# A six-layer perceiver kernel on one core: a new order of loads and of the first stages, gating by halves, output folds of four heads, float32r shift rows, and experts in blocks of 128 rows

## The chip, the cores and the metric

The kernel runs on one core of a Trainium2 chip. The metric is device microseconds of an execution, smaller is better. The version before took 286.87 us in the median of three runs, 286.35 to 287.42.

## The reference

A latent array x of 64 rows and 256 columns goes through six residual layers, each `x = x + layer(layernorm(x))`. I call them a to f, as the kernel does.

- a: cross-attention of x to the first 64 rows of the context, 16 heads of 16, with a causal mask.
- b: layernorm with gamma and beta, a projection to 1024 columns, a gate: the first 512 columns times their sigmoid and a softmax of `-dt`, times the second 512 and their sigmoid (clipped at 15), and a projection back to 256.
- c: a mixture of eight experts with a router, plus two low-rank paths.
- d: attention of 16 heads to all 6272 context rows of 64 columns. Keys are rotated. The weight chains are folded ahead of the scores: `x_qk` from `W_qr` and `W_kr`, and the output weights `x_wo`, each head's product of `w_kc_kv` with its slice of `Wo`.
- e: causal self-attention with 32 heads of 8 and position slopes.
- f: 32 experts of 96 inner columns, the eight largest router values of each row:

```
h = silu(x @ wg) * (x @ wu)
acc = acc + h @ wd * w_e[:, None]
```

Everything is float32 at the interface.

## The kernel before, in words

One core is used. Each engine has its own list of instructions, written by hand, and the lists meet in semaphores that are counted up: `ev("name")` is such a semaphore, `wait_ge` waits until it has reached a count, and `loaded(engine, name)` waits for all loads of a name. No planner orders anything: the order of the work is the order of the text in each engine's block, and of two things on one engine the later one waits for the earlier one even if it could run.

**SP** issues every load (`load`, L365) in one queue: x, constants, the context twice, weights of a, the whole context `ctx_sb` and its rotation table `rope_sb`, three small loads named b (`dt_row`, broadcast to all rows, `columns`, `temp`), then the weights of a, of the key folds (`x_wqr`, `x_wkr`), of b and, behind a wait for the table, of c and d. Those of e and f come much later. `f_down` is one load.

**TensorE** begins with products of constant bf16 data (`keep_warm(n, b)`, L1119, the counts are in the table `W`, L178), which keep its clock up. `turn_x` (L1122) transposes the norm of a stage, `mask_scores` (L1133) writes the mask into the score bank, `small_attention` (L1139) is the attention of a and e. `fold_keys(n)` (L1180, matmuls of L1186) makes a quarter of `x_qk`; 0 and 1 stand behind stage a, 2 behind b's projection (L1224), 3 behind b's output product (L1233). In d, `turn_keys(n)` (L1282) transposes four tiles of keys at a time, `first_queries` (L1356), `wide_part` (L1365) and `last_queries` (L1392) make the queries of eight heads. `fold_output(n)` (L1334) makes the output weights of two heads, each product twice, once for either half of the partitions. Three folds stand ahead of d's turn, five among the first maxima. `max_scores` (L1422) makes scores for the row maxima, `max_row` (L1429) turns the maxima to a row that is added to the scores, `scores_begin` (L1438), `scores_end` (L1444) and `weigh` (L1452) are the attention, in three units of 20, 29 and 49 tiles. In f, `gate_up(u)` (L1593) takes four experts, `turn_mid(u)` (L1603) transposes two blocks of 96 columns (two experts each, one in either half of the rows) and `down(u)` (L1610) multiplies them by `l1_down`, whose contraction has the 96 rows of an expert.

**ScalarE** does the exponentials (L638), `x_qk` copies (L521), and in d copies the turned keys (`keys_high` L547, `keys_twice` L554), the queries (`queries_back` L567, `queries_high` L574) and the folds (`output_weights` L560), in a fixed order. **VectorE** does norms (`norm`, L679 to L685; `norm_b`, L690 to L698), the softmax of a and e (L778 to L787), the rotation's second half (`rope_sin` L709, `rope_sum` L720), the low parts of the keys (`keys_low` L903), the maxima (L964) and the residual adds (L804, L824, L855). In `softmax("a")` it waits for the loads b and takes the minimum of dt (L790) ahead of a's output. **GpSimd (POOL)** does the power of each norm (`norm_scale`, L431), the cosine half of the rotation in one instruction (L442), and adds up probabilities (L461).

## Time and profile before

| | |
|---|---|
| median of three runs | 286.87 us |
| the profiled execution | 286.08 us |
| its span | 284.1 us |
| TensorE busy | 264.1 us, 93% of the span |
| VectorE busy | 172.2 us, 61% |
| ScalarE busy | 100.8 us, 35% |
| GpSimd busy | 88.0 us, 31% |
| chain that ended last | PE 62%, DMA 15%, DVE 14%, SP queue 5%, ACT 2% |

The profiled execution is one run under the profiler; its own time has 2.0 us around the span. A busy TensorE is not one at its peak: the products of constant data count as busy, and a matmul's end is modelled. In the rows, PE is TensorE, PEld its weight loads, DVE VectorE, ACT ScalarE. A float32 product stands in the trace as two records, a float32r or bf16 product as one. The chain follows the last instruction back to what released it, step by step.

### The profile page before, as it was taken

To read this page: it belongs to the slowest core of one execution; us is meant where nothing else is said; L and a number is where in the kernel's file an instruction comes from. 1 tells how busy PE (TensorE), PEld (TensorE's weight loads), DVE (VectorE), ACT (ScalarE), POOL (GpSimd) and SP (SyncE) were. 2 spreads that over 40 slices of the span, in tenths; PEclk is the share of its full clock that TensorE was granted. 3 is DMA by queue.
4 is the path that set the end of the run, shared out by engine and by line. 5 is a ranking of instruction groups with operands and counts; after the bars stand their busy time and mean duration, and the time that the engine had idled before them with its cause. 6 is when DMAs were issued, how large, how long until landed. Compare 5 with 4: busy or idle time off the path is not lost.

```text
span 284.1 us, 3935 instructions
## 1 busy us (share of the span) xinstructions
PE 264.1 (93%) x1488; PEld 148.4 (52%) x1488; DVE 172.2 (61%) x365; ACT 100.8 (35%) x187; POOL 88.0 (31%) x75
## 2 busy tenths in 40 slices
PE   6989899899889999999999988999999998999993
PEld 2437654578667456544556643464544445344441
DVE  1456965356788485875888883543755666755322
ACT  1051153475513533434333442554425510023110
POOL 1072000000001874868667685433333000000000
PEclk9599999999799999999999999999999998899999
DMA  6999999800000000079990000000000034000000
GB/s 164 410 338 415 428 426 415 338 3 1 2 0 2 0 0 0 3 296 403 269 204 2 0 0 0 2 1 0 2 1 0 0 124 181 2 0 2 0 0 12
DMA packets 5042, 31.61 MB, mean 111 GB/s; under 512 B 1088, under 2 KB 1536, under 8 KB 3264
## 3 DMA queue, kind: packets, MB, share of 16 engines
q1 hardware_dynamic: 5024, 31.36, 30.2%
q8 instruction: 12, 0.20, 0.3%
q14 instruction: 6, 0.05, 0.1%
HBM read 31.29 MB, written 0.07 MB: 110 GB/s over the span
## 4 chain that ended last, share of the span: by engine, by line
PE 62%; DMA 15%; DVE 14%; SPq 5%; ACT 2%; issue 1%; POOL 0%; DVEq 0%
PE ps L1452 16%; DMA x_wo<-x_wo 11%; PE ps L1438 8%; DVE key_max L964 7%; PE ps L1422 7%; PE ps L1444 6%; SPq L365 5%; DMA rope_sb<-rope 4%; PE ps L1593 3%; PE ps L1610 3%; PE ps L1334 2%; PE ps L1119 2%; PE ps L1473 2%; PE ps L1392 1%; PE ps L1282 1%
## 5 line engine op out<-in xcount | busy, mean ns | idle before, releaser
L461 POOL TENSOR_TENSOR den_pool<-den_pool,probs 128x512 f32<-128x512 f32 x53 | 68.8, 1299 | 48.1 <-ACT probs L638 43.9
L638 ACT ACTIVATE probs<-ps 128x512 f32<-128x512 f32 x98 | 54.1, 600 | 74.9 <-PE ps L1444 72.9
L964 DVE TENSOR_REDUCE key_max<-ps 128x1 f32<-128x484 f32 (+2 forms) x104 | 61.2, 652 | 19.3 <-PE ps L1422 19.2
L1452 PE MATMUL ps<-probs,kv 128*64 128x512 f32 x196 | 48.8, 605 | 0.9 <-ACT probs L638 0.9
L1422 PE MATMUL ps<-keys,q_hh 128*128 128x484 f32 (+2 forms) x104 | 40.3, 424 | 3.5 <-DVE key_max L964 3.2
L1438 PE MATMUL ps<-q_hh,keys 128*128 128x512 f32 x98 | 40.6, 419 | 0.2 <-ACT probs L638 0.2
L1444 PE MATMUL ps<-q_lm,keys 66*128 66x512 f32 x98 | 38.4, 395 | 0.0
L981 DVE TENSOR_TENSOR ps<-ps,probs 128x512 f32<-128x512 f32 x34 | 23.8, 700 | 21.0 <-ACT probs L638 19.0
L1422 PEld LDWEIGHTS ps<-keys,q_hh 128*128 128x128 f32 x104 | 19.0, 189 | 19.6 <-DVE key_max L964 17.4
L1438 PEld LDWEIGHTS ps<-q_hh,keys 128*128 128x128 f32 x98 | 18.4, 188 | 19.2 <-issue 13.2
L1119 PE MATMUL ps<-warm_data 128*128 128x512 bf16 x93 | 26.0, 409 | 1.1 <-DVE warm_data L811 1.1
L431 POOL TENSOR_TENSOR vec<-vec,cst 64x1 f32<-64x1 f32 (+1 forms) x6 | 3.4, 570 | 72.2 <-DVE vec L681 68.1
L1452 PEld LDWEIGHTS ps<-probs,kv 128*64 128x64 f32 x196 | 11.8, 135 | 22.0 <-ACT probs L638 11.4
L1444 PEld LDWEIGHTS ps<-q_lm,keys 66*128 66x128 f32 x98 | 18.5, 189 | 2.6 <-issue 0.4
L1119 PEld LDWEIGHTS ps<-warm_data 128*128 128x128 bf16 x93 | 8.6, 105 | 13.3 <-issue 6.8
L903 DVE TENSOR_TENSOR keys<-ps,keys 64x512 fp32r<-64x512 f32 (+1 forms) x13 | 8.4, 653 | 8.1 <-ACT keys L547 7.9
L1593 PE MATMUL ps<-l_gu,xT 128*64 128x384 f32 x64 | 11.9, 497 | 0.0
L1108 DVE COPY f_midT<-ps 96x256 f32<-96x256 f32 x8 | 3.4, 420 | 12.3 <-PE ps L1603 12.3
L442 POOL TENSOR_TENSOR kv<-ctx_sb,rope_sb 128x3136 f32<-128x3136 f32 x1 | 6.1, 6132 | 10.9 <-DVE sc_a L782 10.9
L547 ACT ACTIVATE keys<-ps 66x512 fp32r<-66x512 f32 (+1 forms) x13 | 7.3, 561 | 5.9 <-PE ps L1282 5.9
L1610 PE MATMUL ps<-l_down,f_midT 96*64 96x256 f32 x64 | 8.4, 382 | 1.0 <-DVE f_midT L1108 1.0
L1334 PE MATMUL ps<-x_wo,x_kckv 128*64 128x256 f32 x64 | 8.3, 390 | 0.8 <-DMA x_wo<-x_wo 0.8
...
## 6 DMA issues: line engine op xcount, KB each, us to landing
...
```

The costliest lines, as they stand in the source:

```text
L365: sp.dma_start(dst, src).then_inc(ev("ld_" + name), 16)
L461: pool.tensor_tensor(acc, acc, probs[:, (UNIT_BASE[u] + t) % PROBS, :], ALU.add).then_inc(ev(done), 1)
L638: act.activation(probs[:, n % PROBS, :], bank(SCORE_BANK[n % 3], GQ), ACT.Exp).then_inc(ev("probs"), 1)
L964: dve.tensor_reduce(key_max[:, UNIT_GROUP[u], j, k:k + 1], bank(MAX_BANK[n % 3], b - a), AX, ALU.max).then_inc(ev("key_max"), 1)
L981: dve.tensor_tensor(dst, acc, probs[:, (UNIT_BASE[u] + t) % PROBS, :], ALU.add).then_inc(ev(done), 1)
L1119: pe.matmul(bank(b), warm_data[:, :], warm_data[:, :].unsqueeze(1).broadcast_to([P, BANK // P, P]), start=True, stop=True)
L1422: pe.matmul(bank(MAX_BANK[n % 3], b - a), q_hh[:, g * GQ + j * P:g * GQ + (j + 1) * P], keys[:, a:b], start=True, stop=True).then_inc(ev(" ...
L1438: pe.matmul(bank(SCORE_BANK[n % 3], GQ), keys[:, at_k:at_k + P], q_hh[:, g * GQ:(g + 1) * GQ], start=True, stop=False)
L1444: pe.matmul(bank(SCORE_BANK[n % 3], GQ), keys1[0:L + 2, at_k:at_k + P], low_queries(u)[0:L + 2, :], start=False, stop=True).then_inc(ev("s ...
L1452: pe.matmul(bank(ACC_BANK[u], GQ, rows=slice((t % 2) * L, (t % 2) * L + L)), kv[:, UNIT_FIRST[u] + t, 0:L], probs[:, (UNIT_BASE[u] + t) % ...
L1593: ins = pe.matmul(bank(2 + u % 2, 4 * F_I, rows=slice(e * S, e * S + S)), xT[:, d, 0, :], l1_gu[:, d, 2 * u + e, :], start=(d == 0), stop= ...
L1610: ins = pe.matmul(bank(0, D, rows=slice(e * S, e * S + S)), f_midT[:, u % 2, j, e * S:e * S + S], l1_down[:, 4 * u + 2 * j + e, :], start= ...
```

## The change

- Loads: `a_wq` third, the context for a in one load, context and table in two parts each (tiles 0 to 24 and 25 to 48) with `a_wo` between them, b's weights ahead of those of the key folds; `f_down` in six loads, so that four experts' 96 rows fill three blocks of 128.
- Stage a: TensorE does the mask and the turn first, then keys, queries and values; ScalarE scales the queries; the softmax of a and e keeps its scores in PSUM; VectorE's wait for b and the minimum of dt come after the softmax, ahead of the residual add. POOL rotates in two parts as the loads land.
- Stage b: projection in two halves in two banks, each gate's clip and sigmoid by halves; key folds 0 and 1 behind the projection, 2 and 3 behind the output product.
- Rotation sums of the second part after c's activations; key turns wait for the part they need.
- Output folds: four heads each, every product once, in banks 4, 6, 1, 2; ScalarE copies each fold in four pieces of 64 rows. Folds 0 and 1 stand in d among the key turns, 2 and 3 among the first maxima.
- Shift rows: the maxima's halves stand behind 64 zero columns, in float32r, with a float32r identity.
- Stage f: two steps of gates at a time in four banks, turns and down products on three blocks of 128 rows.
- Other counts of `keep_warm`.

The diff, cut to its core:

```diff
-FOLD_BANK = (2, 3, 2, 1, 2, 1, 0, 4)
-FOLDS_EARLY = 3
+FOLD_BANK = (4, 6, 1, 2)
+FOLD_OPS = 4
...
-W = dict(start=11, xT=3, d_xT=3, a_softmax=8, a_probs=2, a_o=2, a_oT=2, b_norm=4, b_gate=2, c_norm=6,
- max=0, q_high=5, d_norm=2, max_row=1, e_norm=5, e_xT=2, e_softmax=14, e_probs=1, e_o=2, e_oT=2, f_norm=11)
...
+W = dict(start=9, xT=3, a_xT=2, a_softmax=8, a_probs=2, a_o=2, a_oT=2, b_norm=16, b_gate=1, c_norm=2,
+ max=0, q_high=5, d_norm=5, max_row=1, e_norm=16, e_xT=2, e_softmax=14, e_probs=1, e_o=2, e_oT=2, f_norm=11)
...
     load("cst", cst[:, :], dram["cst"])
-    load("actx", a_ctx[:, 0, :], dram["ctx_t"])
-    load("actx", a_ctx[:, 1, :], dram["ctx_t"])
+    load("awq", a_wq[:, :, :], dram["a_wq"])
+    load("actx", a_ctx[:, :, :], dram["ctx_t"].unsqueeze(1).broadcast_to([L, 2, S]))
     load("awkv", a_wkv[:, :], dram["a_wkv"])
-    load("awq", a_wq[:, :, :], dram["a_wq"])
-    load("ctx", ctx_sb[:, :, :], dram["ctx"])
-    load("rope", rope_sb[:, :, :, :], dram["rope"])
+    for part, at_t in enumerate(ROPE_TILES):
+        load(f"ctx{part}", ctx_sb[:, at_t, :], dram["ctx"][:, at_t, :])
+        load(f"rope{part}", rope_sb[:, :, at_t, :], dram["rope"][:, :, at_t, :])
+        if part == 0:
+            load("awo", a_wo[:, :, :], dram["a_wo"])
     load("b", dt_row[:, :], dram["dt"].partition_broadcast(P))
     load("b", columns, dram["columns"])
     load("b", temp, dram["temp"].partition_broadcast(P))
-    load("awo", a_wo[:, :, :], dram["a_wo"])
+    load("bw", b_win[:, :, :], dram["b_win"])
+    load("bw", b_wout[:, :, :], dram["b_wout"])
     load("wr", x_wqr[:, :, :], dram["x_wqr"])
     load("wr", x_wkr[:, :, :], dram["x_wkr"])
-    load("bw", b_win[:, :, :], dram["b_win"])
-    load("bw", b_wout[:, :, :], dram["b_wout"])
...
-    load("fdown", l1_down[:, :, :], dram["f_down"])
+    experts = dram["f_down"].rearrange("f (n k e) d -> f k n e d", k=4, e=2)
+    blocks = l1_down[:, :, :, :].rearrange("p (n c) e d -> p c n e d", c=F_CH)
+    for k in range(4):
+        row = 0
+        while row < F_I:
+            at_r = k * F_I + row
+            n = min(F_I - row, P - at_r % P)
+            load("fdown", blocks[at_r % P:at_r % P + n, at_r // P, :, :, :], experts[row:row + n, k, :, :, :])
+            row += n
...
+    for part, at_t in enumerate(ROPE_TILES):
+        n = at_t.stop - at_t.start
+        loaded(pool, f"ctx{part}")
+        loaded(pool, f"rope{part}")
...
+    loaded(act, "cst")
+    act.activation(ident_r[:, :], ident, ACT.Copy).then_inc(ev("ident_r"), 1)
+    act.wait_ge(ev("a_q_psum"), 1)
+    act.activation(qT, bank(3, DC * S).rearrange("p (c s) -> p c s", c=DC), ACT.Copy,
+                   scale=att["a"]["scale"]).then_inc(ev("a_q"), 1)
...
+    for half in range(2):
+        hs = slice(4 * half, 4 * half + 4)
+        act.wait_ge(ev("b_clipped"), half + 1)
+        act.activation(b_sig[:, hs, :], b_clip[:, hs, :], ACT.Sigmoid).then_inc(ev("b_sigmoid"), 1)
...
-        act.activation(x_wo[:, 2 * n:2 * n + 2, :], bank(FOLD_BANK[n]).rearrange("p (h d) -> p h d", h=2),
-                       ACT.Copy).then_inc(ev("wo_fold"), 1)
+        heads = x_wo[:, 4 * n:4 * n + 4, :].rearrange("p (c e) d -> p c e d", e=2)
+        for e in range(2):
+            src = bank(FOLD_BANK[n], rows=slice(e * L, e * L + L)).rearrange("p (c d) -> p c d", c=2)
+            for half in range(2):
+                act.activation(heads[half * L:half * L + L, :, e, :], src, ACT.Copy).then_inc(ev("wo_fold"), 1)
...
     keys_twice(1)
-    for n in range(2, 4):
+    for n in range(2, 5):
         keys_high(n)
         keys_twice(n)
-    for n in range(FOLDS_EARLY):
-        output_weights(n)
-    for n in range(4, 6):
+        if n == 3:
+            queries_back(0)
+    keys_high(5)
+    queries_back(1)
+    keys_twice(5)
+    keys_high(6)
+    keys_twice(6)
+    output_weights(0)
+    keys_high(7)
+    keys_twice(7)
+    output_weights(1)
+    for n in range(8, KGROUPS):
         keys_high(n)
         keys_twice(n)
-    queries_back(0)
-    keys_high(6)
-    queries_back(1)
-    keys_twice(6)
-    for n in range(7, 10):
-        keys_high(n)
-        keys_twice(n)
-    queries_high(0)
-    for n in range(10, KGROUPS):
-        keys_high(n)
-        keys_twice(n)
+        if n == 8:
+            queries_high(0)
     queries_back(2)
-    output_weights(3)
+    output_weights(2)
     act.wait_ge(ev("qwide_psum"), 1)
...
-    output_weights(4)
-    output_weights(5)
+    output_weights(3)
     act.preload_act_table(ACT.Exp)
-    output_weights(6)
-    output_weights(7)
...
-        capped = [mark(dve.tensor_tensor(sc[:, hs, :], scores[:, hs, :], cap, ALU.min)) for hs in halves]
+        capped = [mark(dve.tensor_tensor(scores[:, hs, :], scores[:, hs, :], cap, ALU.min)) for hs in halves]
...
-            link(dve, dve.tensor_reduce(row_max[:, hs], sc[:, hs, :], AX, ALU.max))
-            dve.tensor_tensor(sc[:, hs, :], sc[:, hs, :], each(row_max, hs),
+            link(dve, dve.tensor_reduce(row_max[:, hs], scores[:, hs, :], AX, ALU.max))
+            dve.tensor_tensor(sc[:, hs, :], scores[:, hs, :], each(row_max, hs),
...
-        if t == "a":
-            loaded(dve, "b")
-            dve.tensor_reduce(dt_min, dt_row[:, :], AX, ALU.min).then_inc(ev("dt_min"), 1)
-            dve.reciprocal(temp_inv, temp).then_inc(ev("temp_inv"), 1)
...
+    turned_twice("a")
     loaded(dve, "cst")
     for c in range(DC):
         key_blocks("a", c)
     value_blocks("a")
-    turned_twice("a")
-    queries("a")
     softmax("a")
+    loaded(dve, "b")
+    dve.tensor_reduce(dt_min, dt_row[:, :], AX, ALU.min).then_inc(ev("dt_min"), 1)
+    dve.reciprocal(temp_inv, temp).then_inc(ev("temp_inv"), 1)
...
+    rope_sin(0, 0)
+    rope_sin(0, 1)
...
+    dve.wait_ge(ev("b_proj"), 2)
+    dve.tensor_scalar(b_clip[:, 4:8, :], gate, -15.0, 15.0, ALU.max, ALU.min).then_inc(ev("b_clipped"), 1)
...
-    rope_sum(0, 0)
-    rope_sum(0, 1)
+    rope_sin(1, 0)
+    rope_sin(1, 1)
     dve.wait_ge(ev("b_out"), 1)
...
-    rope_sum(1, 0)
+    rope_sum(0, 0)
...
-    rope_sum(1, 1)
+    rope_sum(0, 1)
...
+    rope_sum(1, 0)
+    rope_sum(1, 1)
...
     turned_twice("d", 5)
-    for n in range(4, 7):
-        keys_low(n)
+    keys_low(4)
     rotate(0)
+    keys_low(5)
+    keys_low(6)
+    rotate(1)
     keys_low(7)
-    rotate(1)
     keys_low(8)
-    keys_low(9)
     dve.wait_ge(ev("q_high"), 1)
     dve.tensor_copy(q_hh[L:2 * L, 0:GQ], q_hh[0:L, 0:GQ].bitcast(F32)).then_inc(ev("q_high_twice"), 1)
     queries_low(0, q_lm0[0:L, :])
-    for n in range(10, KGROUPS):
+    for n in range(9, KGROUPS):
         keys_low(n)
...
     keep_warm(W["start"], 7)
+    loaded(pe, "cst")
+    mask_scores("a")
+    turn_x("a", nrm, "a", warm=(W["a_xT"], 7))
     loaded(pe, "actx")
     loaded(pe, "awkv")
     for c in range(DC):
         ins = pe.matmul(bank(1, S, c * S), a_wkv[:, c * P:(c + 1) * P], a_ctx[:, 0, :],
                         start=True, stop=True)
     ins.then_inc(ev("a_k_psum"), 1)
-    pe.matmul(bank(2, D), a_ctx[:, :, :].rearrange("p e s -> p (e s)"), a_wkv[:, D:2 * D],
-              start=True, stop=True).then_inc(ev("a_v_psum"), 1)
-    loaded(pe, "cst")
-    turn_x("a", nrm, "a")
-    mask_scores("a")
...
+    pe.matmul(bank(2, D), a_ctx[:, :, :].rearrange("p e s -> p (e s)"), a_wkv[:, D:2 * D],
+              start=True, stop=True).then_inc(ev("a_v_psum"), 1)
     small_attention("a")
-    fold_keys(0)
-    fold_keys(1)
...
-    fold_keys(2)
+    for half in range(2):
+        for e in range(B_INNER // P):
+            at_e = half * B_INNER + e * P
+            for d in range(DC):
+                ins = pe.matmul(bank(1 + half, S, e * S), b_win[:, d, at_e:at_e + P], xT[:, d, 0, :],
+                                start=(d == 0), stop=(d == DC - 1))
+        ins.then_inc(ev("b_proj"), 1)
+    fold_keys(0)
+    fold_keys(1)
...
+    fold_keys(2)
     pe.wait_ge(ev("qk_fold"), 1)
     fold_keys(3)
     keep_warm(W["c_norm"], 1)
...
+        pe.wait_ge(ev("roped"), 2 if 4 * n + 4 <= ROPE_TILES[0].stop else 4)
...
-        for h in range(2):
-            for half in range(2):
-                ins = pe.matmul(bank(FOLD_BANK[n], D, h * D, rows=slice(half * L, half * L + L)),
-                                x_kckv[:, 2 * n + h, :], x_wo[:, 2 * n + h, :], start=True, stop=True)
+        for c in range(2):
+            for e in range(2):
+                h = 4 * n + 2 * c + e
+                ins = pe.matmul(bank(FOLD_BANK[n], D, c * D, rows=slice(e * L, e * L + L)),
+                                x_kckv[:, h, :], x_wo[:, h, :], start=True, stop=True)
...
-    loaded(pe, "wo")
-    for n in range(FOLDS_EARLY):
-        fold_output(n)
...
-    turn_keys(4)
-    turn_keys(5)
...
     first_queries(QHK_BANK[0], range(0, GH // 2)).then_inc(ev("qhk_psum"), 1)
+    turn_keys(4)
+    loaded(pe, "kcq")
+    wide_part(0)
+    first_queries(QHK_BANK[1], range(GH // 2, GH)).then_inc(ev("qhk_psum"), 1)
+    turn_keys(5)
+    wide_part(1)
     turn_keys(6)
-    first_queries(QHK_BANK[1], range(GH // 2, GH)).then_inc(ev("qhk_psum"), 1)
-    turn_keys(7)
-    loaded(pe, "kcq")
-    pe.wait_ge(ev("wo_fold"), FOLDS_EARLY)
-    wide_part(0)
-    wide_part(1)
-    turn_keys(8)
+    loaded(pe, "wo")
+    fold_output(0)
     pe.wait_ge(ev("q_roped"), 2)
     last_queries(0, range(0, GH // 2))
-    turn_keys(9)
+    turn_keys(7)
+    fold_output(1)
+    turn_keys(8)
     pe.wait_ge(ev("q_roped"), 4)
     last_queries(0, range(GH // 2, GH)).then_inc(ev("q_psum"), 1)
+    turn_keys(9)
     turn_keys(10)
     turn_keys(11)
-    keep_warm(W["q_high"], 6)
+    pe.wait_ge(ev("wo_fold"), 2 * FOLD_OPS)
+    keep_warm(W["q_high"], 7)
...
-            ins = pe.matmul(bank(SHIFT_BANK, P, j * P, rows=slice(L, L + 2)), q_max_split[:, j, :].bitcast(F32),
-                            ident, start=True, stop=True)
+            ins = pe.matmul(bank(SHIFT_BANK, P, j * P, rows=slice(0, L + 2)), q_max_pad[:, 2 * j:2 * j + L + 2],
+                            ident_r[:, :], start=True, stop=True)
...
-            fold_output(3)
+            fold_output(2)
...
-        elif m < 2 * GH + 3:
+        elif m == 2 * GH + 1:
             pe.wait_ge(ev("q_low"), 1)
-            fold_output(m - 2 * GH + 3)
+            fold_output(3)
...
     pe.wait_ge(ev("q_wide"), 2)
-    fold_output(6)
     max_row(0)
-    pe.wait_ge(ev("wo_fold"), FOLDS_EARLY + 3)
     for t in range(3):
+        pe.wait_ge(ev("wo_fold"), min(3 + t, 4) * FOLD_OPS)
         scores_begin(0, t)
-    fold_output(7)
     pe.wait_ge(ev("q_shift"), 1)
...
+        if u >= 4:
+            pe.wait_ge(ev("f_mid"), 2 * u - 6)
...
+    def turn_mid(n):
+        if n >= 2:
+            pe.wait_ge(ev("f_midT"), n - 1)
+        pe.wait_ge(ev("f_mid"), 4 * n + 4)
+        for c in range(F_CH):
+            ins = pe.transpose(bank(6 + n % 2, P, c * P), f_mid[:, n % 2, c * P:(c + 1) * P], ident)
...
+    def down(n):
+        pe.wait_ge(ev("f_midT"), n + 1)
+        for c in range(F_CH):
             for e in range(2):
-                ins = pe.matmul(bank(0, D, rows=slice(e * S, e * S + S)), f_midT[:, u % 2, j, e * S:e * S + S],
-                                l1_down[:, 4 * u + 2 * j + e, :], start=(u + j == 0),
...
+                ins = pe.matmul(bank(0, D, rows=slice(e * S, e * S + S)), f_midT[:, n % 2, c, e * S:e * S + S],
+                                l1_down[:, F_CH * n + c, e, :], start=(n + c == 0),
+                                stop=(n == F_PAIRS - 1 and c == F_CH - 1))
...
     gate_up(0)
-    for u in range(F_STEPS):
-        if u + 1 < F_STEPS:
-            gate_up(u + 1)
-        if u:
-            down(u - 1)
-        turn_mid(u)
-    down(F_STEPS - 1)
+    gate_up(1)
+    for n in range(F_PAIRS):
+        if n + 1 < F_PAIRS:
+            gate_up(2 * n + 2)
+            gate_up(2 * n + 3)
+        turn_mid(n)
+        if n:
+            down(n - 1)
+    down(F_PAIRS - 1)
```

## Rows read from the trace of the kernel before

**Rows 1.** The page, TensorE's granted clock in 40 slices of the span, in tenths.
```profile
PEclk9599999999799999999999999999999998899999
```

**Rows 2.** Timeline of VectorE, stages a and b: start us, us, engine, line, operation.
```profile
18.38 0.69 DVE L790 TENSOR_REDUCE vec<-dt_row 128x1 f32<-128x512 f32 x1 [1.29 <-DMA vec<-temp]
...
21.21 0.42 DVE L824 TENSOR_TENSOR res<-ps,res 64x256 f32<-64x256 f32 x1 [1.17 <-PE ps L1176]
...
23.34 0.40 DVE L696 TENSOR_SCALAR nrm<-res,vec 64x256 f32<-64x256 f32 x1 [0.81 <-POOL vec L431]
```

**Rows 3.** Timeline of TensorE, stages b and c, same columns.
```profile
21.55 2.64 PE L1186 MATMUL ps<-x_wkr,x_wqr 64*96 64x64 f32 x32 [0.38 <-DMA x_wkr<-x_wkr]
...
25.09 0.33 PE L1129 MATMUL ps<-cst,nrm 64*128 64x64 f32 x2
...
26.21 3.75 PE L1224 MATMUL ps<-xT,b_win 128*128 128x64 f32 x32
...
32.87 1.94 PE L1233 MATMUL ps<-b_wout,b_z 128*64 128x256 f32 x8 [0.88 <-DVE b_z L851]
...
37.65 0.33 PE L1129 MATMUL ps<-cst,nrm 64*128 64x64 f32 x2
```

**Rows 4.** Timeline of all engines, stage d up to the first maxima.
```profile
56.95 2.87 PE L1334 MATMUL ps<-x_wo,x_kckv 128*64 128x256 f32 x24 [0.85 <-DMA x_wo<-x_wo]
...
57.62 0.40 DVE L685 TENSOR_SCALAR nrm<-res,vec 64x256 f32<-64x256 f32 x1
...
61.45 1.90 PE L1356 MATMUL ps<-xT,x_wq 128*128 128x64 f32 x16
...
65.79 2.85 PE L1365 MATMUL ps<-qhk,x_kcq 128*96 128x64 f32 x32
...
76.96 0.58 PE L1422 MATMUL ps<-keys,q_hh 128*128 128x512 f32 x1
```

**Rows 5.** The chain that ended last, among the first maxima: start us, us, what.
```profile
91.94 1.01 PE ps L1334 x8
...
94.97 1.03 PE ps L1429 x8
```

**Rows 6.** Timeline of TensorE ahead of stage e.
```profile
235.46 1.24 PE L1119 MATMUL ps<-warm_data 128*128 128x512 bf16 x5
237.52 0.33 PE L1129 MATMUL ps<-cst,nrm 64*128 64x64 f32 x2 [0.82 <-DVE nrm L685]
```

**Rows 7.** The chain that ended last, stage f.
```profile
257.39 0.47 PE ps L1577 x4
...
263.91 1.44 PE ps L1593 x8
265.35 0.86 PE ps L1610 x8
...
280.80 0.43 DVE res L804
```

**Rows 8.** Groups by line and shape, key and fold copies: busy us, mean ns.
```profile
L903 DVE TENSOR_TENSOR keys<-ps,keys 64x512 fp32r<-64x512 f32 x12 | 8.1, 683 | 6.6 <-ACT keys L547 6.5
...
L554 ACT ACTIVATE keys<-keys 64x512 fp32r<-64x512 f32 x12 | 7.4, 628 | 0.3
L547 ACT ACTIVATE keys<-ps 66x512 fp32r<-66x512 f32 x12 | 7.0, 585 | 4.7 <-PE ps L1282 4.7
```

**Rows 9.** Timeline of ScalarE, four exponentials in a row.
```profile
225.19 2.07 ACT L638 ACTIVATE probs<-ps 128x512 f32<-128x512 f32 x4 [1.87 <-PE ps L1444]
```

**Rows 10.** Busy time of two stretches: PE, PEld, DVE, ACT, POOL, clock, DMA.
```profile
71.00:72.50 1.50, 0.28 (x3) 0.01 (x1) 1.44 (x5) 1.15 (x2) 0.00 (x0) 1.00 0.00 0
73.00:76.00 3.00, 3.00 (x22) 2.62 (x21) 1.68 (x4) 1.15 (x2) 0.00 (x0) 0.50 0.02 5
```

**Rows 11.** Groups by line and shape, VectorE's reductions from SBUF and from PSUM.
```profile
L964 DVE TENSOR_REDUCE key_max<-ps 128x1 f32<-128x512 f32 x20 | 12.3, 683 | 2.2 <-PE ps L1422 2.1
...
L781 DVE TENSOR_REDUCE vec<-sc_e 128x8 f32<-128x512 f32 x2 | 1.4, 677 | 0.0
```

126 lines of the change are left out of this document (51 added, 75 removed).

## The prediction

> **What bounds the kernel now.** I read the page first: by the chain that ended last TensorE carries most of the span, with a DMA share that ends where the output weights land. The clock row of the page [rows 1] shows the granted clock below full in the slice from 7 us, in the one from 71 and in those from 234. Then the timelines, engine by engine, along the stages. The first stage ends when VectorE adds its output to the residual at 21.21; VectorE had waited before for the last of the three small loads named b, and took the minimum of dt at 18.38 [rows 2]. TensorE turns the second stage's norm at 25.09, though it was ready at 23.74 [rows 2, 3]: two key folds stood ahead, and they waited for their weights until 21.55. In the fourth stage (d) the norm is ready at 58.02, but TensorE is in three output folds that waited for x_wo until 56.95; the first queries start at 61.45 and the first score maxima at 76.96 [rows 4]. From there to 98 VectorE's maxima and single folds alternate [rows 5], the long attention follows, then stages e and f, TensorE's again [rows 6, 7].
>
> A sum is made against the profiled execution, 286.08 us (span 284.1), which is 0.8 below the median of the runs shown; I carry the differences to that median, 286.87.
>
> **Stage a and b.** The first loads, the mask product and the turn are reordered, the key blocks wait less, ScalarE scales the queries, ScalarE makes a float32r identity before it (one copy, covered by the wait for the loads). All this ends in the same residual add, and ahead of it now stands VectorE's wait for b with the minimum of dt. Behind that wait on VectorE is everything of b's norm, and TensorE waits for that. On SP b's loads have moved past a_wo (256 KB more ahead of them) while one small load less and an earlier a_wq fill the start; I let them land as before. Then minimum and reciprocal (0.69 and some 0.1) put the add at 19.1 or, with the quicker start, 18.8. The bounds are 18.0 (0.8 earlier) and 21.2 (no gain at all). The norm takes 2.53 from the add (21.21 to 23.74) [rows 2], so the turn comes at 21.4, the projection 1.12 later and lasts 3.75 [rows 3]: done at 26.3. The gating by halves hides behind what TensorE does next: folds 0 and 1 now follow the projection, 2.64, one warm product, then the output product of 1.94, and folds 2 and 3, half of the 2.64 and a tail each, 1.5: 34.4 for the turn of c with two warm products [rows 3], against 37.65. Before, TensorE idled 2.9 between projection and output product with one fold in it. So **c starts 3.2 earlier** if the clock holds. POOL's rotation in two halves, and VectorE's halves of it behind the gates, lie beside this: what waits on them are the key turns, ten microseconds on.
>
> **The norm d to the first maxima.** The folds' wait for x_wo is gone, so TensorE turns d at once: N, the norm's end, moves from 58.02 to 54.8. What follows is longer. The copy of xT now stands behind a key subtraction (0.683 [rows 8]) on VectorE, so queries start at N+1.2. First queries 1.90 [rows 4], a key turn, half of the 2.85 for the wide part [rows 4], queries again, a key turn; then ScalarE has a key copy ahead of the query copy and TensorE waits some 1.2; wide part, key turn: N+10.3. From there ScalarE's queue sets the pace: three pairs of key copies (0.585 and 0.628) [rows 8], the query copy and **two output folds of four copies each**. Before, eight copies of 128x512 did all folds; now sixteen of 64x512. Four independent activations in a row take 2.07 [rows 9], so two folds cost 4.1 (bounds: 0 if ScalarE idles there anyway, 4.7 at 0.585 a copy, as the key copies of that width; I take 2.07 since the copies depend on nothing). That is 3.6+0.6+4.1, N+18.9 with the small gaps. VectorE's duplicate, low half and next key subtraction (three steps of 0.6 to 0.7, as the last in [rows 8]), one more key turn and five warm products give the first maxima at N+22.4, that is 77.2 against 76.96: **+0.2**. TensorE's new wait for eight fold copies comes just there and is met; behind it are the warm products alone.
>
> **The clock.** Before, TensorE sat idle for most of 71.0 to 72.5 and the granted clock fell to 1.2 GHz from 73 to 76 [rows 10]. The change opens two such holes: stage a's own output product should end at 16 to 18 (21.2, less the 1.3 that VectorE waited for b, less 2 to 4 for the slice of [rows 1] at half clock), the sixteen warm products after it take 3.4 to 3.9, and the turn of b comes at 21.4; and before the first maxima TensorE waits for ScalarE for most of N+16 to N+21. I take both as falls of 3.3 us, the three of the row and a little at its edges: the first makes the projection 1.65 longer, the second the last key turn, the warm products and the first maxima about 1.5. Bounds: 0 and, if one falls twice, 5. **+3.15**.
>
> **The maxima.** Five folds stood between or behind the maxima, two are left. One of those gone lay between two maxima and one ahead of the first scores, 1.01 each on the chain; the shift row costs 1.03 with 8 records [rows 5] and now 4: 0.4 to 0.6 less, bounds 0 and 0.6, since float32r with 128 columns stands nowhere in the trace. **-2.2** once and **-1.0** for the two later shift rows. The scores' waits for fold copies 12 and 16 are met: ScalarE is idle there but for the query copies.
>
> **Stage e.** Sixteen warm products for five. The five end 0.82 before the turn at 237.52 [rows 6]; eleven more at 0.21 to 0.25 (1.24 for five, with the tail of the last) move it 1.35 later. In return the clock should not fall at 240, which lets the scores overlap: -0.4. **+0.95** (0.3 to 1.6). The softmax keeps its scores in PSUM: four operations of 128x512 on the path. A reduction from SBUF takes 677, one from PSUM 683 [rows 11], so this costs nothing.
> The Trainium skill, "VectorE: DVE Perf Modes", section on the TRN2 errata, speaks against it: 120 fixed cycles from PSUM against 58 from SBUF. By that the sum would be 0.26 higher (4 x 62 cycles); the two rows differ from the rule, and I go by them.
>
> **Stage f.** Before, from 257.86 to 280.80, TensorE did eight gate products (1.44 with the switch) and eight down products (0.86) in cycles of 2.66, with single waits at the start and at the end [rows 7]. Now a pair of gates is followed by three turns and twelve down records for sixteen (128 rows instead of 96). The cycle leaves 0.36 for two turns and 0.14 of switch in the gates, an estimate. Gates 8 x 1.44 less 4 x 0.14 (half of them follow a gate) = 11.0, downs 8 x 0.86 x 12/16 = 5.2, turns 4 x 0.45: 17.9 against 22.9; the wait for the first activation falls away, as four banks let the gates run on, and so do the two waits at the end. **-5.0** (bounds -4.4 with every switch, -5.9 with none). Six loads instead of one for f_down cost SP five more issues near 125 us; behind them is only the late gate load, which waits until 230. POOL's memset of the shift row lies in its idle time between c and d.
>
> **Sum:** +0.2 + 3.15 - 2.2 - 1.0 + 0.95 - 5.0 = -3.9; 286.87 - 3.9 = 283.0.
>
> **Rivals.** *The clock holds* in both holes: -7.05, 279.8. For it: the first hole closes if stage a's product comes at 18, and the warm products of stages a and e are as many as fill a hole; against it: the second hole is longer than the one ahead of the fall at 73. Chance 0.25. *The fold copies are hidden*: ScalarE idles more in d than I count, and two folds cost nothing: 4.1 less, 278.9. For it: ScalarE is busy for 35% of the span; against it: in my schedule its queue has no gap from N+10.3. Chance 0.12. *The split loads land late*: the two extra loads ahead of b each hold it as the tiny last load did, whose wait was 1.29 [rows 2]: 2.6 on top, 285.6, which is within 0.5%. Chance 0.10.
> The Trainium skill, "DMA: Bandwidth & Descriptors", section on one DMA's anatomy, gives about 2.0 us fixed for a DMA (measured on the gpsimd path); by that it would be 4.0 and 287.0. No run here shows it for this queue.
> *Slower*: the clock stays at 1.2 GHz from b's first hole through the many waits up to the maxima. A stretch of TensorE work at that clock costs half its length; from -7.05 it takes 8.5 to reach +0.5%, that is 17 us of such work between 19 and 85. From there it decides; 20 us give 289.8. Before, three or four slices show such a clock [rows 1], never for so long in one piece. Chance 0.08.
>
> **Numbers.** The forecast keeps 0.45, with its own spread of 280.5 to 286. A measurement of this kernel can tell about 0.5% (1.4 us) from no change. Faster: forecast, clock and hidden copies, 0.82, less 0.01 for the forecast's upper end: 0.81. Same: the late loads and that end, 0.11. Slower 0.08. The range 278.0 to 286.5 leaves out the slow case, the hidden copies with a clock that holds as well, and the lower end of the clock rival: 0.18.
>
> **What would show it.** Right: the turn of c near 34 to 36; the first maxima no earlier than 76, with ScalarE in fold copies just ahead of the query copy; one score row product of four records; stage f in 17.5 to 18.5 from the router's product to the last add; the turn of e 1.3 later after its mask products. Wrong: first maxima at 73 or before (copies hidden), a full granted clock through 19 to 85, the residual add of a at 16 or at 21, or stage f over 20.

## The result, and the profile after

The changed kernel takes 0.9852 of the time before, with a 95% interval of 0.9822 to 0.9882: of 286.87 us that is 282.6, and 283.0 was forecast (range 278.0 to 286.5). Both kernels have executions more than 1.5% above their fastest (12 of 22 after, with TensorE's clock down for longer than in the others, 6 of 22 before); the ratio leaves these out, while over all runs the medians are level, 286.86 after and 286.90 before.

The profile below is of an execution of the changed kernel of 281.54 us, with a span of 279.4 (before: 286.08 and 284.1). Its clock row on the page, in 40 slices, answers to [rows 1]:

```profile
PEclk9999999999889899999999999999999999999999
```

The slice at 7 us and those from 234 are full now; the dips lie between 70 and 98. From here on every line is read against its counterpart of before. First TensorE and VectorE (timelines) in stages a and b, as [rows 2, 3]:

```profile
16.57 1.08 PE L1197 MATMUL ps<-a_wo,oT 128*64 128x256 f32 x4
17.58 3.63 PE L1140 MATMUL ps<-warm_data 128*128 128x512 bf16 x16
21.33 0.34 PE L1150 MATMUL ps<-cst,nrm 64*128 64x64 f32 x2
...
22.45 3.76 PE L1245 MATMUL ps<-xT,b_win 128*128 128x64 f32 x32
...
29.03 1.94 PE L1255 MATMUL ps<-b_wout,b_z 128*64 128x256 f32 x8
...
34.01 0.34 PE L1150 MATMUL ps<-cst,nrm 64*128 64x64 f32 x2
```

```profile
18.09 0.69 DVE L836 TENSOR_REDUCE vec<-dt_row 128x1 f32<-128x512 f32 x1 [1.57 <-DMA vec<-temp]
...
18.76 0.40 DVE L839 TENSOR_TENSOR res<-ps,res 64x256 f32<-64x256 f32 x1
```

VectorE still waits for the tiny last load of b, 1.57, and its landing has hardly moved (18.09 for 18.38). But the residual add now follows 0.67 after the start of that minimum and no longer stands at 21.21, since stage a's output is there. The turn of b has no hole ahead of it; the turn of c comes 3.64 earlier than before.

Stage d, TensorE, then ScalarE (timelines), as [rows 4]:

```profile
54.45 0.33 PE L1150 MATMUL ps<-cst,nrm 64*128 64x64 f32 x2 [0.90 <-DVE nrm L705]
...
73.68 0.60 PE L1306 MATMUL ps<-cst,kv 128*66 128x128 f32 x4 [3.00 <-DVE keys L919]
75.99 1.03 PE L1306 MATMUL ps<-cst,kv 128*66 128x128 f32 x4 [1.71 <-DVE keys L919]
76.82 2.15 PE L1140 MATMUL ps<-warm_data 128*128 128x512 bf16 x5
78.59 0.61 PE L1442 MATMUL ps<-keys,q_hh 128*128 128x512 f32 x1
```

```profile
66.17 2.42 ACT L585 ACTIVATE x_wo<-ps 64x512 f32<-64x512 f32 x4
...
69.78 2.42 ACT L585 ACTIVATE x_wo<-ps 64x512 f32<-64x512 f32 x4
72.22 0.59 ACT L568 ACTIVATE keys<-ps 66x512 fp32r<-66x512 f32 x1
...
73.38 0.57 ACT L598 ACTIVATE q_hh<-ps 64x512 fp32r<-64x512 f32 x1
```

And VectorE's key subtraction between the two:

```profile
72.85 0.69 DVE L919 TENSOR_TENSOR keys<-ps,keys 64x512 fp32r<-64x512 f32 x1 [2.92 <-ACT keys L568]
```

The norm of d ends at 54.39 (53.99 and 0.40 for its last step) where it ended at 58.02. The first maxima, though, come at 78.59, where they came at 76.96. What lies between has grown from 18.94 to 24.20. TensorE waits for VectorE's key subtraction; that waits 2.92 for the key copy of 72.22, and this one stands in ScalarE's queue behind two times four fold copies, without a gap from 65.0 on. So the wait that the row names (DVE keys) is not the cause: one has to go on to what the named instruction itself waited for. Behind the idle time the granted clock is down as well. By windows (length, then busy time of PE, PEld, DVE, ACT and POOL, then the granted clock, DMA share and GB/s):

```profile
75.50:79.00 3.50, 3.01 (x10) 1.72 (x11) 1.63 (x3) 1.93 (x4) 0.29 (x1) 0.55 0.00 0
92.00:98.00 6.00, 3.95 (x19) 2.63 (x19) 3.54 (x9) 4.63 (x7) 4.86 (x5) 0.81 0.01 3
```

The second of them is the end of the maxima, as [rows 5]:

```profile
95.88 0.68 PE L1451 MATMUL ps<-ident_r,q_max_pad 128*66 128x128 f32 x4 [2.05 <-DVE q_max_pad L1011]
96.36 1.59 PE L1460 MATMUL ps<-q_hh,keys 128*128 128x512 f32 x3
97.75 0.63 PE L1466 MATMUL ps<-q_lm,keys 66*128 66x512 f32 x1
```

The fold that used to fill TensorE's wait for the maxima is gone, TensorE idles 2.05, and the shift row and the first score products run at the lower level. Stages e and f, as [rows 6, 7]:

```profile
238.02 0.33 PE L1150 MATMUL ps<-cst,nrm 64*128 64x64 f32 x2
...
257.28 0.60 PE L1597 MATMUL ps<-f_wr,xT 128*128 128x32 f32 x4
...
273.24 2.81 PE L1630 MATMUL ps<-l_down,f_midT 128*64 128x256 f32 x24
```

The last down product ends at 276.05 (280.75 before). TensorE has no idle time in f any more; before, it waited 0.51 ahead of each of the last two down products.

Put together, each stretch from one mark to the next (before, after), in one execution of each kernel. The marks behind the first maxima in TensorE's timeline of before:

```profile
97.84 0.50 PE L1444 MATMUL ps<-q_lm,keys 66*128 66x512 f32 x1
...
231.76 1.95 PE L1473 MATMUL ps<-x_wo,ctx_un 128*64 128x256 f32 x16
...
257.25 0.60 PE L1577 MATMUL ps<-f_wr,xT 128*128 128x32 f32 x4
...
279.67 1.08 PE L1610 MATMUL ps<-l_down,f_midT 96*64 96x256 f32 x8 [0.51 <-DVE f_midT L1108]
```

| stretch | before | after | difference | forecast |
|---|---|---|---|---|
| start to the end of the norm of d | 58.02 | 54.39 | -3.63 | -3.2 + 1.65 |
| to the first maxima | 18.94 | 24.20 | +5.26 | +3.4 + 1.5 |
| to the first scores' second product | 20.88 | 19.16 | -1.72 | -2.2 |
| to the output product of d's last unit | 133.92 | 133.02 | -0.90 | -1.0 |
| to the router's product of f | 25.49 | 26.51 | +1.02 | +0.95 |
| to the last down product's end | 23.50 | 18.77 | -4.73 | -5.0 |

The third mark stands at 97.84 and 97.75, the fourth at 231.76 and 230.77, the router's product at 257.25 and 257.28. So up to the router's product the two kernels are level. All 4.7 us between the two spans is stage f; what a to c win, d and the added constant products ahead of e give back.

### The profile page after: what moved, and what is told of

Its sections match the earlier page's. It is cut to its first block, busy times and chain, and to the rows that moved or that the text cites. A ratio compares the mean times of both kernels' runs of the same rounds, so it can differ in the third digit from the quotient of the medians.

```text
span 287.5 us, 3870 instructions
## 1 busy us (share of the span) xinstructions
PE 266.9 (93%) x1445; PEld 153.4 (53%) x1445; DVE 171.3 (60%) x361; ACT 106.5 (37%) x198; POOL 88.1 (31%) x77
## 4 chain that ended last, share of the span: by engine, by line
PE 75%; DVE 13%; ACT 4%; DMA 3%; SPq 2%; issue 1%; POOL 0%; DVEq 0%
PE ps L1474 17%; PE ps L1442 8%; PE ps L1460 8%; DVE key_max L980 6%; PE ps L1466 6%; PE ps L1140 4%; PE ps L1612 4%; DMA vec<-temp 3%; PE ps L1288 2%; SPq L369 2%; PE ps L1371 2%; PE ps L1630 2%; PE ps L1495 2%; PE ps L1380 2%; PE ps L1207 2%; ACT x_wo L585 2%
## 5 line engine op out<-in xcount | busy, mean ns | idle before, releaser
L980 DVE TENSOR_REDUCE key_max<-ps 128x1 f32<-128x484 f32 (+2 forms) x104 | 61.2, 650 | 19.3 <-PE ps L1442 19.1
L1442 PE MATMUL ps<-keys,q_hh 128*128 128x484 f32 (+2 forms) x104 | 41.5, 443 | 3.4 <-DVE key_max L980 3.2
L1466 PE MATMUL ps<-q_lm,keys 66*128 66x512 f32 x98 | 39.5, 406 | 0.0
L1140 PE MATMUL ps<-warm_data 128*128 128x512 bf16 x114 | 31.5, 411 | 1.1 <-DVE warm_data L824 1.1
L1442 PEld LDWEIGHTS ps<-keys,q_hh 128*128 128x128 f32 x104 | 20.2, 202 | 18.6 <-DVE key_max L980 15.1
L1460 PEld LDWEIGHTS ps<-q_hh,keys 128*128 128x128 f32 x98 | 18.6, 190 | 18.8 <-issue 13.0
L1466 PEld LDWEIGHTS ps<-q_lm,keys 66*128 66x128 f32 x98 | 19.1, 195 | 2.8 <-DVE q_lm L1025 0.5
L1140 PEld LDWEIGHTS ps<-warm_data 128*128 128x128 bf16 x114 | 10.8, 104 | 14.7 <-issue 5.7
L1306 PE MATMUL ps<-cst,kv 128*66 128x128 f32 x49 | 9.2, 323 | 3.9 <-DVE keys L919 3.9
L1612 PE MATMUL ps<-l_gu,xT 128*64 128x384 f32 x64 | 10.9, 489 | 0.0
L585 ACT ACTIVATE x_wo<-ps 64x512 f32<-64x512 f32 x16 | 9.4, 590 | 1.9 <-PE ps L1354 1.6
L1306 PEld LDWEIGHTS ps<-cst,kv 128*66 128x66 f32 x49 | 6.0, 139 | 5.6 <-issue 5.2
## 6 DMA issues: line engine op xcount, KB each, us to landing
l_down<-f_down SPq DMA_DIRECT2D x2, 768.0 KB, 16.8
```

The lines of the kernel that those rows point to most:

```text
L585: act.activation(heads[half * L:half * L + L, :, e, :], src, ACT.Copy).then_inc(ev("wo_fold"), 1)
L980: dve.tensor_reduce(key_max[:, UNIT_GROUP[u], j, k:k + 1], bank(MAX_BANK[n % 3], b - a), AX, ALU.max).then_inc(ev("key_max"), 1)
L1140: pe.matmul(bank(b), warm_data[:, :], warm_data[:, :].unsqueeze(1).broadcast_to([P, BANK // P, P]), start=True, stop=True)
L1306: ins = pe.transpose(bank(n % 2, P, (t % 4) * P, rows=slice(0, L + 2)), kv[:, t, :], ident)
L1442: pe.matmul(bank(MAX_BANK[n % 3], b - a), q_hh[:, g * GQ + j * P:g * GQ + (j + 1) * P], keys[:, a:b], start=True, stop=True).then_inc(ev(" ...
L1460: pe.matmul(bank(SCORE_BANK[n % 3], GQ), keys[:, at_k:at_k + P], q_hh[:, g * GQ:(g + 1) * GQ], start=True, stop=False)
```

## The experiments

**The changed kernel once more**, with no edit, for its stages (the profile above).

> The changed kernel once more, for its stages. Theory of the prediction: 283.0 us; turn of b near 21.4 after a hole that lets the clock fall; turn of c 34.4; norm of d 54.8; first maxima 22.4 later; turn of e 1.35 later than with five constant products; stage f 17.9 from the router's product to its end. Rival (clock holds in both holes): 279.8, first maxima 1.5 earlier and the granted clock full from 19 to 85. Rival (clock low in one long piece): over 288, with a row of slices at half clock between 19 and 85.

Measured: 281.54 for the profiled execution, ratio to before 0.9826 (0.9751 to 0.9902). Turn of b 21.33, of c 34.01, first maxima 24.2 after the norm; the clock holds in b and falls ahead of the first maxima. It is the forecast with one of its two falls.

**Constant products around the turn of d.**

```diff
-W = dict(... d_norm=5 ...)
+W = dict(... d_norm=10 ...)
-            turn_x("d", nrm, "d", 5, warm=(0, 7))
+            turn_x("d", nrm, "d", 5, warm=(4, 7))
```

> Nine more constant products around the turn of d: ten instead of five ahead of it, four instead of none behind it. Theory (the idle microsecond ahead of the turn of d and the one behind it let the granted clock fall): the granted clock is full from 54 to 70, the first queries take 1.9 and not 2.7, and the time is 0 to 6 us shorter than that of the changed kernel, according to how long its clock was down there. Rival (the clock falls from what comes before or after, not from these two holes): the stretch from 54 to 70 is as before, and the nine products cost up to 0.6 us more.

Ratio 0.989 (0.9829 to 0.9951). The two holes are filled, but the stretch from 54 to 70 has a full clock in this profile and in the one above, so there was nothing to win; the turn of d comes 0.4 later (54.87), 0.3 of which stands already at the turn of c, ahead of the edit. It can't tell the two theories apart.

**Stage f as before**: `gate_up`, `turn_mid`, `down`, their counterparts on ScalarE and VectorE, and the single load are taken from the kernel before, all else stays.

> The changed kernel with stage f as it was before: two gate banks, blocks of 96 rows, 16 down records for 12, one load. Theory: 5.0 us slower than the changed kernel (4.4 to 5.9), all of it between the router's product and the end; stages a to e unchanged. Rival (the gates are bound by their loads or by VectorE, and the pairs bring little): under 3 us. Rival (the gain is more than counted, because waits fall away as well): over 6.

Ratio to before 1.003 (0.9978 to 1.0083): with the old stage f nothing of the gain is left. TensorE's timeline of this kernel (line numbers differ by some):

```profile
259.42 0.60 PE L1584 MATMUL ps<-f_wr,xT 128*128 128x32 f32 x4
...
281.84 1.08 PE L1617 MATMUL ps<-l_down,f_midT 96*64 96x256 f32 x8 [0.51 <-DVE f_midT L1116]
```

From the router's product to the last end it takes 23.50, as before the change, against 18.77: 4.73, between 4.4 and 5.9. Blocks, banks and loads went back together, so their shares are not shown. Stages a to e were not as in the profile above, though their text is the same: the router's product comes 2.1 later, which stands already at the turn of c (36.10 for 34.01), and in stage b the granted clock was 0.76 from 28 to 35 and the output product took 3.58 for 1.94.

**Half of the fold copies.**

```diff
-                    for half in range(2):
-                        act.activation(heads[half * L:half * L + L, :, e, :], src, ACT.Copy).then_inc(ev("wo_fold"), 1)
+                    act.activation(heads[0:L, :, e, :], src, ACT.Copy).then_inc(ev("wo_fold"), 2)
```

> Only two of the four pieces of each output fold are copied (eight activations less; half of the rows of the output weights are left as loaded, so this part is left out of the computation). Theory (ScalarE's queue sets the pace between the norm of d and the first maxima): two folds at half cost move the first maxima 2.1 to 2.4 us earlier against the norm of d, and the time falls by as much, with 0 to 0.6 more from the folds among the maxima. Rival (the copies are hidden): the first maxima stand where they stood, and the time falls by less than 0.5.

Ratio 0.9859 (0.9765 to 0.9954), so no gain shows in the time: in this profile the clock was 0.50 from 58 to 70 and had moved everything behind it by some five microseconds. The wait in question answers anyway (TensorE's timeline):

```profile
76.76 0.60 PE L1305 MATMUL ps<-cst,kv 128*66 128x128 f32 x4 [0.67 <-DVE keys L918]
```

3.00 has become 0.67: 2.33 less for four copies less ahead of it, as the theory of ScalarE's queue has it. That stands in one profile under another clock; the next two settle it.

**Folds and copies earlier.** TensorE makes fold 0 behind the turn of d and fold 1 behind the fifth key turn, in its own idle times, and ScalarE copies them where it idles.

```diff
-            load("kcq", x_kcq[:, :, :], dram["x_kcq"])
             load("wo", x_kckv[:, :, :], dram["x_kckv"])
             load("wo", x_wo[:, :, :], dram["x_wo"])
+            load("kcq", x_kcq[:, :, :], dram["x_kcq"])
...
+            output_weights(0)
             keys_high(5)
             queries_back(1)
             keys_twice(5)
+            output_weights(1, (0,))
             keys_high(6)
             keys_twice(6)
-            output_weights(0)
             keys_high(7)
             keys_twice(7)
-            output_weights(1)
+            output_weights(1, (1,))
...
             turn_x("d", nrm, "d", 5, warm=(0, 7))
+            loaded(pe, "wo")
+            fold_output(0)
...
             turn_keys(5)
+            fold_output(1)
             wide_part(1)
             turn_keys(6)
-            loaded(pe, "wo")
-            fold_output(0)
...
             turn_keys(7)
-            fold_output(1)
```

> The changed kernel with the two output folds of d moved: their weights are loaded ahead of x_kcq, fold 0 stands behind the turn of d (TensorE idles 0.93 there for xT), fold 1 behind the key turn ahead of the second wide part (idle 0.95 for the query copy), and ScalarE copies fold 0 from about 59.4 to 62.0 and half of fold 1 from 63.4, where it idles 2.64 and 1.58 in the changed kernel. Theory (the eight fold copies in ScalarE's queue from 66 to 72 set the first maxima): the wait of the key turn at 73.68 for keys, 3.00, falls below 1, the first maxima come 3 to 4.5 earlier than 78.59, and the time is 3 to 5 us below the 281.5 of the changed kernel. Rival (VectorE's rotation and key subtractions, or TensorE's own chain, set the pace): less than 1 us.

Ratio to before 0.9683 (0.9623 to 0.9743), median 277.95. TensorE and ScalarE (timelines):

```profile
53.74 0.34 PE L1151 MATMUL ps<-cst,nrm 64*128 64x64 f32 x2 [0.90 <-DVE nrm L706]
...
69.95 0.60 PE L1307 MATMUL ps<-cst,kv 128*66 128x128 f32 x4 [0.30 <-DVE keys L920]
72.26 0.60 PE L1307 MATMUL ps<-cst,kv 128*66 128x128 f32 x4 [1.70 <-DVE keys L920]
...
73.59 0.59 PE L1443 MATMUL ps<-keys,q_hh 128*128 128x512 f32 x1
```

```profile
58.66 2.42 ACT L585 ACTIVATE x_wo<-ps 64x512 f32<-64x512 f32 x4
...
62.67 1.19 ACT L585 ACTIVATE x_wo<-ps 64x512 f32<-64x512 f32 x2
...
67.27 1.21 ACT L585 ACTIVATE x_wo<-ps 64x512 f32<-64x512 f32 x2
```

The wait is 0.30, and the first maxima come 19.85 after the turn of d, where the changed kernel took 24.14 (78.59 - 54.45): 4.3 us. Of these, 3.0 lie ahead of the last key turn in the lines above (72.26 - 53.74 for 75.99 - 54.45); 1.3 lie between it and the first maxima (1.33 for 2.60), where the clock does not fall now.

**Folds earlier on TensorE alone**, the loads too, with ScalarE's queue as in the changed kernel.

> The kernel with early folds, but with ScalarE's queue as in the changed kernel: TensorE makes both folds in its idle times, ScalarE copies them behind the sixth and the seventh key copies as before. It tells apart what of the 4.3 us between the norm of d and the first maxima came from which engine. Theory (ScalarE's queue): the first maxima stay at 23 to 24.2 after the turn of d (24.1 in the changed kernel, 19.9 with early folds and early copies), and the time is within 1 us of the changed kernel. Rival (TensorE's chain, the folds took its time): 20 to 21 after the turn, and 3 to 4 us faster than the changed kernel.

```profile
53.72 0.34 PE L1150 MATMUL ps<-cst,nrm 64*128 64x64 f32 x2 [0.90 <-DVE nrm L705]
...
72.99 1.03 PE L1306 MATMUL ps<-cst,kv 128*66 128x128 f32 x4 [3.00 <-DVE keys L919]
...
77.91 0.99 PE L1442 MATMUL ps<-keys,q_hh 128*128 128x512 f32 x1
```

The wait is 3.00 again and the maxima come 24.19 after the turn; ratio 0.993 (0.9892 to 0.9968), slower than the changed kernel by more than the 1 us allowed, with a longer fall of the clock (0.54 from 70 to 75, 0.50 from 75 to 80). Moving TensorE's two folds brought nothing by itself. This kernel and the one before it differ in ScalarE's order alone, and 4.3 us lie between them (24.19 and 19.85): that is the place of the copies.

**Shift rows in float32.**

```diff
-                    ins = pe.matmul(bank(SHIFT_BANK, P, j * P, rows=slice(0, L + 2)), q_max_pad[:, 2 * j:2 * j + L + 2],
-                                    ident_r[:, :], start=True, stop=True)
+                    ins = pe.matmul(bank(SHIFT_BANK, P, j * P, rows=slice(L, L + 2)), q_max_split[:, j, :].bitcast(F32),
+                                    ident, start=True, stop=True)
```

> The changed kernel with the three shift rows as float32 products of two columns, eight records, as before the change. Theory: each is 0.4 to 0.6 longer (1.03 for 0.43 to 0.68) and all three lie on the path: 1.2 to 1.8 us slower in all. Rival (the two later ones lie beside ScalarE's exponentials): 0.6, from the first alone, or less.

The second shift row with the product behind it, in this kernel and then in the changed one (timelines):

```profile
128.80 1.03 PE L1451 MATMUL ps<-cst,q_max_pad 128*2 128x128 f32 x8
129.77 0.50 PE L1460 MATMUL ps<-q_hh,keys 128*128 128x512 f32 x1
```

```profile
125.87 0.41 PE L1451 MATMUL ps<-ident_r,q_max_pad 128*66 128x128 f32 x4
126.11 0.45 PE L1460 MATMUL ps<-q_hh,keys 128*128 128x512 f32 x1
```

0.97 from start to start for 0.24: 0.73, and 0.60 at the third (0.96 for 0.36). From the first shift row to d's last output product it is 137.17 for 134.89, 2.28 more, somewhat above the 1.2 to 1.8, since the first row here also ran at the lower clock. From the first scores' second product on, with the two later rows in it, it is 133.92 (101.11 to 235.03) for 133.02, the 133.92 of before the change. The profiled execution took 285.78, 4.2 above the changed kernel's; the other 2.0 came ahead of the shift rows, in stage b:

```profile
29.34 3.61 PE L1255 MATMUL ps<-b_wout,b_z 128*64 128x256 f32 x8
```

This product took 1.94 in the profile above; the granted clock was 0.76 from 28 to 35 here. The ratio to before, 1.0153 (1.0066 to 1.0239), holds more than the shift rows: its four times, 285.78 to 292.61, go with mean granted clocks from 0.982 down to 0.947.

**Five constant products ahead of e**, `e_norm=5`.

> Five constant products ahead of the turn of e, not sixteen. Theory: the turn of e comes 1.35 earlier against the last output product of d, the granted clock falls near 240 for some 3 us and the projections take 0.4 longer; 0.9 us faster in all. Rival (the sixteen are hidden by the norm): the turn does not move, and the fall costs 0.4: slower by that.

From d's last output product to the router's product 25.01 (232.62 to 257.63) for 26.51: 1.5 less, more than the 0.9. The clock did not fall behind it in this profile, so against this profile the sixteen gave nothing back; before the change, with five as well, it was 0.59 from 240 to 244. So five held it in one profile and not in the other. The ratio, 0.98 (0.97 to 0.99), can't tell 1.5 us.

**Four constant products ahead of b**, `b_norm=4`.

> Four constant products ahead of the turn of b, not sixteen, so that TensorE idles some 2.6 us there. Theory (the sixteen hold the clock): the granted clock falls behind the turn, the projection takes some 1.65 longer than 3.76, and the turn of c comes that much later than 34.0, with no other change. Rival (the clock would hold anyway): the turn of c stays at 34.0 and the projection at 3.76.

One execution, 292.32. The turn of b and that of c in TensorE's timeline, and the window between:

```profile
21.79 0.47 PE L1150 MATMUL ps<-cst,nrm 64*128 64x64 f32 x2 [2.68 <-DVE nrm L716]
...
23.45 6.93 PE L1245 MATMUL ps<-xT,b_win 128*128 128x64 f32 x32
...
42.12 0.34 PE L1150 MATMUL ps<-cst,nrm 64*128 64x64 f32 x2
```

```profile
21.70:38.50 16.80, 16.71 (x77) 14.04 (x78) 7.75 (x17) 2.02 (x4) 0.00 (x0) 0.50 1.03 422
```

TensorE idled 2.68, and then the granted clock was 1.2 GHz, not for the 3.3 of the theory but for 16.8: the projection took 6.93 and the turn of c came 8.1 later than 34.01. The direction is that of the theory and the size five times its 1.65. With one execution it stays open how often this happens; the next kernel shows such a fall again, behind a hole of 2.37.

**Key folds 0 and 1 behind stage a again**, and their loads ahead of b's.

```diff
+            fold_keys(0)
+            fold_keys(1)
             keep_warm(W["b_norm"], 0)
...
-            fold_keys(0)
-            fold_keys(1)
+            fold_keys(2)
             keep_warm(W["b_gate"], 0)
...
-            fold_keys(2)
             pe.wait_ge(ev("qk_fold"), 1)
             fold_keys(3)
```

> The changed kernel with key folds 0 and 1 back behind stage a, fold 2 behind the projection of b, their weights loaded ahead of those of b, and four constant products behind them; all else of stages a and b as changed. Theory (the order of loads and folds carried the 3.6 us of stages a to c): the folds wait for their weights until 21 or later, the turn of b comes at 24 to 25 and the turn of c 2.5 to 3.5 later than 34.0; the time grows by as much. Rival (the earlier end of stage a or the gating by halves carried it): the turn of c under 1 us later.

(`b_norm` is 4, and x_wqr and x_wkr are loaded ahead of b_win.) The folds waited 2.37 for their weights, until 19.68. The turn of b came at 26.10 and that of c at 43.45, but the clock was 0.51 from 19.6 to 37, so the size of the order's own share can't be read. The profiled execution took 290.99, the other three 295.54 to 304.51.

**The same with eleven constant products in that hole.**

> The same, with eleven constant products ahead of the key folds in place of four behind them, so that TensorE does not idle 2.4 us for their weights (the granted clock was 0.51 from there on to 37, which hides what the order alone costs). Theory (the order of folds carried the gain of stages a to c): the turn of b comes near 23, after the folds, the projection takes its 3.76, and the turn of c comes 2.5 us or more later than 34.0. Rival (the earlier residual add of a and the gating by halves carried it; the folds only change places with TensorE's wait for the gates): the turn of c at 34.2 to 35.

In the profiled execution (293.49) the clock fell there all the same, to 0.50 from 28 to 35, so its marks don't answer. The lowest of its four times (281.60, 287.05, 293.09, 293.49) is level with the lowest of the changed kernel, 281.27. That speaks for the rival, that the order of the folds carries little of the 3.6 when the clock holds, but one time doesn't show it.

**All that the runs pointed to**: folds and copies early, and

```diff
-W = dict(... d_norm=5, ... e_norm=16 ...)
+W = dict(... d_norm=8, ... e_norm=8 ...)
+            keys_low(9)
             queries_low(0, q_lm0[0:L, :])
-            for n in range(9, KGROUPS):
+            for n in range(10, KGROUPS):
...
-                if m == 2:
+                if m == 0:
                     turn_keys(KGROUPS - 1)
...
+            pe.wait_ge(ev("wo_fold"), 3 * FOLD_OPS)
+            scores_begin(0, 0)
+            keep_warm(5, 0)
             max_row(0)
-            for t in range(3):
-                pe.wait_ge(ev("wo_fold"), min(3 + t, 4) * FOLD_OPS)
+            for t in range(1, 3):
+                pe.wait_ge(ev("wo_fold"), 4 * FOLD_OPS)
```

> The kernel with early folds and early copies, and beside that: eight constant products, not sixteen, ahead of the turn of e; eight, not five, ahead of that of d; the first score product and five constant products in the idle 2.05 ahead of the first shift row; the last key turn behind the first maxima, not the third; and the key subtraction 9 ahead of the low part of the queries on VectorE. Theory: against early folds 1.5 less in e, 0.8 less from the subtraction, 1.0 from the last key turn, up to 1 from the clock at the first shift row: 272 to 274. Rival (the maxima are bound by VectorE and take back what is won ahead of them; the clock falls near 240 again): 275 to 276.

Ratio to before 0.9613 (0.9572 to 0.9654), median 273.65, in the expected 272 to 274. The clock row of its page, and three lines of TensorE's timeline:

```profile
PEclk9999999999999999999999999999999999999999
```

```profile
73.30 0.58 PE L1444 MATMUL ps<-keys,q_hh 128*128 128x512 f32 x1
...
89.32 0.43 PE L1453 MATMUL ps<-ident_r,q_max_pad 128*66 128x128 f32 x4 [0.72 <-DVE q_max_pad L1013]
...
90.54 0.50 PE L1468 MATMUL ps<-q_lm,keys 66*128 66x512 f32 x1 [0.27 <-DVE q_lm L1027]
```

From the first maxima to the first scores' second product it takes 17.24 for 19.16, by all edits there together, and from d's last output product to the router's product 25.02 for 26.51. The interval overlaps that of the early folds alone (0.9623 to 0.9743), and no run takes the edits apart.

## Why the prediction was right, and where not

**Stages a to c: right.** Residual add 18.76 for 18.8 to 19.1, turn of b 21.33 for 21.4, turn of c 34.01 for 34.4. The wait for b with the minimum of dt does end last ahead of the add, as argued. The rival of the split loads falls: the wait for the last load of b ends 0.3 earlier than before, not 2.6 later. That the order of the folds carried the gain was not shown by the runs. The rows split it: of the 3.64, 2.45 stand already at the residual add (21.21, now 18.76), ahead of any fold; 1.3 come between the norm and the turn of b (23.74 to 25.09 before, 21.28 to 21.33 now), where the folds had stood.

**The clock in b: not in the profile, but in two others.** In the profile above the rival of a clock that holds was right, and the step that failed is "I take both as falls of 3.3 us", for the first hole. Stage a's product ended at 17.65, near the late end of my 16 to 18, and the sixteen constant products end 0.1 ahead of the turn: no hole, a full clock, +1.65 too much. But the sixteen do not always hold it. In two kernels with the same stages a and b (stage f as before, shift rows in float32) the output product of b took 3.58 and 3.61 for 1.94, and the turn of c came at 36.10 and 35.99 for 34.01: there the fall came and cost the 1.6 of the forecast. The hole ahead of the turn of b was 0.46 and 0.31 in these; with 1.02 (constant products around the turn of d) and 0.56 (five ahead of e) the clock held. So this hole does not decide by itself, and what does is open. Where it was opened to 2.68 on purpose, the one profile has 8.1 us, beyond my bound of 5 for both falls. So the slower rival names a mechanism that exists; its 17 us of low clock is about what that profile shows.

**Norm d to the first maxima: right, in cause and nearly in size.** "ScalarE's queue sets the pace", with "two output folds of four copies each": 24.2 against 22.4 + 1.5. The term of the copies was low: I took 2.07 for four, from activations that depend on nothing, and bounded at 4.7 for eight; they took 2.42 each time, 4.84. The second fall of the clock was there and measured 1.3 for 1.5 (2.60 from the last key turn to the first maxima, 1.33 where the clock holds). The rival of hidden copies is refuted by two kernels that differ in the place of the copies alone: 4.3 us lie between them, 1.3 of them the clock's; with TensorE's folds moved and the copies left, nothing was won.

**The maxima: right in kind.** -1.72 for -2.2. My own terms, two folds of 1.01 and 0.4 to 0.6 for the first shift row, come to 2.4 to 2.6, so the 2.2 was too small by its own working. The missing part is a wait that I had not seen: with the single folds gone TensorE idles 2.05 ahead of the first shift row, and the clock falls there. The row and three score products take 1.87 (95.88 to 97.75). At a full clock the row took 0.27 in the last kernel (0.43 with its tail, for 0.68 here) and the three products 0.89 before the change: the fall cost about 0.7.

**Later shift rows, stage e, stage f: right.** -0.90, +1.02 and -4.73 for -1.0, +0.95 and -5.0; undoing the shift rows and stage f gave the same 0.90 and 4.73 back. In e the turn comes 1.49 later against the output product (5.76 before, 7.25 after, from 231.76 to 237.52 and 230.77 to 238.02), the rest is 0.47 shorter. My 1.35 for the turn was low by its own terms: eleven products at 0.21 to 0.25, less 0.82, are 1.5 to 1.9. The 0.47 is the fall that did not come, but five products held the clock as well in their one profile, so it is not shown to be the sixteen's doing. In f the gates and turns were as estimated; twelve down records take 1.4, not 1.3. From the end of the router's product to the start of the last add it is 18.3 (257.81 to 276.10), within my 17.5 to 18.5.

**PSUM or SBUF: the rows decide.** The softmax of a now reduces from PSUM and then once from SBUF (VectorE's timeline):

```profile
12.56 0.41 DVE L799 TENSOR_REDUCE vec<-ps 128x4 f32<-128x256 f32 x1
...
13.35 0.41 DVE L804 TENSOR_REDUCE vec<-sc_a 128x4 f32<-128x256 f32 x1
```

Both take 0.41. The Trainium skill's "VectorE: DVE Perf Modes", section on the TRN2 errata, would have the first 62 cycles longer; these rows, like [rows 11], don't show it, and the term stays at nothing.

**The sum.** Of the 0.8 between -3.9 and the -4.7 of the two spans, 1.65 is the fall in b that didn't come and 0.4 the earlier norm; +0.4 between norm and maxima, +0.5 in the maxima, +0.1 in the later shift rows, +0.1 in e and +0.3 in f go against it. So the nearness of 283.0 and 282.6 is in part luck: errors of 2.1 and 1.3 with opposite signs, and a first fall that comes in some executions and not in others.
